# A decoder layer: the place of one PSUM copy in ScalarE's order

### What is the reference?

```python
def _mhsa(X, ln_g, ln_b, Wq, bq, Wk, bk, Wv, bv, Wo, bo):
    Xn = (X - mu) * jax.lax.rsqrt(var + EPS) * ln_g + ln_b
    Q = split_heads(Xn @ Wq + bq)
    K = split_heads(Xn @ Wk + bk)
    V = split_heads(Xn @ Wv + bv)
    scores = jnp.einsum('bhqd,bhkd->bhqk', Q, K) / jnp.sqrt(jnp.float32(D_HEAD))
    scores = jnp.where(causal, scores, jnp.float32(-jnp.inf))
    A = jax.nn.softmax(scores, axis=-1)
    AV = jnp.einsum('bhqk,bhkd->bhqd', A, V)
    AV = AV.swapaxes(-2, -3).reshape(X.shape[:-1] + (D_MODEL,))
    return AV @ Wo + bo
...
x = _layernorm(x + attention(x))
x = _layernorm(x + long_convolution(ctx, ctx, x))
x = _layernorm(x + mlp_and_experts(x))
```

### What does the change do?

In ScalarE's loop over the tiles, `values_out(b)` moves from the end of the turn to a place between the two halves of `high_cols(b + 1)`, which is split into two functions for it. No instruction is added or taken away.

```diff
-            def high_cols(b):
+            def high_keys(b):
                 nc.scalar.copy(kT_hi[:, b % 2, :, :], kT[:, b % 2, :, :]).then_inc(s["kT_hi_ready"], 1)
+
+            def high_queries(b):
                 nc.scalar.copy(qT_hi[:, b % 2, :, :, :].rearrange("p c e t -> p (c e t)"),
                                qT[:, b % 2, :, :, :].rearrange("p c e t -> p (c e t)")).then_inc(s["qT_hi_ready"], 1)
...
-            high_cols(0)
+            high_keys(0)
+            high_queries(0)
...
                 conv_out(2 * b + 1, 1)
                 if b + 1 < B:
-                    high_cols(b + 1)
+                    high_keys(b + 1)
+                values_out(b)
+                if b + 1 < B:
+                    high_queries(b + 1)
                 if b + 2 < B:
                     norm_cols(b + 2)
                     norm_high(b + 2)
-                values_out(b)
```

### What did one profiled run look like?

How to read it: one execution, slowest core, us unless ns; L and a number is a source line. 1 busy time by engine, 2 the same in 40 slices (tenths; PEclk the granted TensorE clock), 3 DMA queues, 4 the chain that set the end, 5 groups by cost and what they waited for, 6 DMA issues and landing times.

```text
span 262.4 us, 5628 instructions
## 1 busy us (share of the span) xinstructions
PE 234.7 (89%) x2128; PEld 192.5 (73%) x2128; DVE 190.8 (73%) x474; ACT 125.5 (48%) x297; POOL 141.4 (54%) x208
## 2 busy tenths in 40 slices
PE   8588697979797979878699999999999999999991
PEld 2464485857676766547699998888888688999991
DVE  4287857687669675548979953899999985777644
ACT  1453657666675857466246277544385423111100
POOL 3348629394757657597568889012325664333211
PEclk9999999999999999999889999999999999999997
DMA  6994000000000003560000000000000000000001
GB/s 179 386 348 121 2 0 5 2 0 2 0 2 2 1 2 129 217 219 0 2 0 1 2 0 4 1 0 0 2 0 0 1 2 0 20 22 21 22 22 58
DMA packets 9210, 11.84 MB, mean 45 GB/s; under 512 B 864, under 2 KB 8032, under 8 KB 9184
## 3 DMA queue, kind: packets, MB, share of 16 engines
q1 hardware_dynamic: 8896, 11.21, 12.7%
q10 hardware_dynamic: 288, 0.27, 0.5%
HBM read 10.43 MB, written 1.05 MB: 44 GB/s over the span
## 4 chain that ended last, share of the span: by engine, by line
PE 71%; DVE 10%; ACT 8%; POOL 5%; issue 4%; DMA 1%; POOLq 0%; DVEq 0%; ACTq 0%
PE ps L1136 10%; PE ps L1137 10%; PE ps L1135 10%; PE ps L1270 9%; PE ps L1348 8%; PE ps L1145 6%; PE ps L1257 3%; PE ps L1220 2%; ACT xnT L558 2%; PE ps L1236 2%; PE ps L1243 1%; POOL pT L436 1%; PE ps L1368 1%; PE ps L1396 1%; PE ps L1458 1%
## 5 line engine op out<-in xcount | busy, mean ns | idle before, releaser
L436 POOL TENSOR_SCALAR_AFFINE_SELECT pT<-pT 128x512 f32<-128x512 f32 x32 | 24.1, 778 | 35.4 <-ACT pT L597 35.4
L1270 PE MATMUL ps<-kv,toep 128*128 128x288 f32 x96 | 30.0, 422 | 0.5 <-ACT Y L610 0.5
L525 POOL TENSOR_TENSOR hT_lo<-gs,hT_hi 128x512 fp32r<-128x512 f32 x9 | 12.2, 1352 | 30.1 <-ACT hT_hi L724 30.1
L610 ACT COPY Y<-ps 128x320 f32<-128x320 f32 x32 | 14.4, 448 | 25.1 <-PE ps L1270 25.1
L842 DVE TENSOR_REDUCE negmax<-ps 128x4 bf16<-128x512 f32 x32 | 19.8, 681 | 1.4 <-PE ps L1194 1.4
L597 ACT ACTIVATE pT<-ps 128x512 f32<-128x512 f32 x32 | 17.3, 599 | 5.9 <-PE ps L1220 5.9
L1270 PEld LDWEIGHTS ps<-kv,toep 128*128 128x128 f32 x96 | 16.2, 189 | 5.0 <-issue 2.1
L719 ACT ACTIVATE gs<-ps 128x512 f32<-128x512 f32 x16 | 9.6, 599 | 19.6 <-PE ps L1137 19.6
L1135 PE MATMUL ps<-down_hi,hT_lo 128*128 128x256 f32 x64 | 18.2, 284 | 0.0
L520 POOL TENSOR_TENSOR rstd<-var,power 128x1 f32<-128x1 f32 x8 | 4.4, 550 | 25.4 <-DVE var L1089 25.4
L1136 PE MATMUL ps<-down_hi,hT_hi 128*128 128x256 f32 x64 | 18.0, 282 | 0.0
(11 more groups left out here) (215 smaller groups left out, 747.8 us busy)
## 6 DMA issues: line engine op xcount, KB each, us to landing
toep<-in_L_xattn_ssm_kernel SPq DMA_DIRECT2D x4, 512.0 KB, 9.3
kk<-in_ctx SPq DMA_DIRECT2D x1, 1152.0 KB, 9.4
gate_sb<-in_L_ffn_gate_w SPq DMA_DIRECT2D x1, 1024.0 KB, 4.8
up_sb<-in_L_ffn_up_w SPq DMA_DIRECT2D x1, 1024.0 KB, 8.4
down_sb<-in_L_ffn_down_w SPq DMA_DIRECT2D x1, 1024.0 KB, 5.7
out<-y_out SPq DMA_DIRECT2D x8, 128.0 KB, 1.7
x_sb<-in_x SPq DMA_DIRECT2D x1, 768.0 KB, 10.7
deT<-in_L_ffn_down_embed SPq DMA_DIRECT2D x1, 512.0 KB, 7.9
```

Source lines behind the costliest of these rows:

```text
L436: nc.gpsimd.affine_select(out=pT[:, r, :, :, :].rearrange("p t e q -> p (t e) q"), in_=pT[:, r, :, :, :].rearrange("p t e q -> p (t e) q") ...
L525: nc.gpsimd.tensor_tensor(hT_lo[:, m, 512 * g:512 * (g + 1)], gs[:, u % 3, :], hT_hi[:, m, 512 * g:512 * (g + 1)], ALU.subtract).then_inc( ...
L610: nc.scalar.copy(Y[:, c, h, :, :, WR:YW].rearrange("p b d i -> p (b d) i"), conv_ps.rearrange("p (b i) -> p b i", i=HD)).then_inc(s["Y_rea ...
L1270: last = M(conv_ps.rearrange("p (b n) -> p b n", n=NPR)[:, :, 0:NU], toep[:, h, d * P:(d + 1) * P], kv[:, h // 2 % 2, k, h % 2, :, :, :].r ...
```

### How fast was the old version?

| what | before |
|---|---|
| time, median of 3 runs (lowest, highest) | 265.7 us (265.39, 265.86) |
| the profiled execution, its time | 264.16 us |
| the profiled execution, its span | 262.4 us |
| TensorE matmul busy | 234.7 us (89%) |
| VectorE busy | 190.8 us (73%) |
| GpSimd busy | 141.4 us (54%) |
| ScalarE busy | 125.5 us (48%) |
| the chain that ended last, TensorE's share | 71% |
| idle time of TensorE that ended with the copy `values_out` | 9.5 us, 7 times of 8 |
| of it ahead of the transposes of tile 0 / tiles 1 to 5 | 2.06 us / 1.40 to 1.41 us each |

### Faster or slower?

New time over old: 0.9728, so faster.

| | before | after |
|---|---|---|
| time, median | 265.54 us (4 runs, 264.29 to 265.86) | 258.1 us (4 runs, 257.27 to 258.9) |
| ratio of after to before, 95% interval | | 0.9728 [0.9676, 0.9781] |
| the profiled execution: time, span | 264.16 us, 262.4 us | 258.9 us, 257.1 us |

The kernel is faster by 7.4 us in the medians. 259.0 us was forecast, with a range of 257.6 to 261.6.

The account below looks back on a forecast made before the run. TensorE was taken to bound attention, waiting 1.40 us per tile for ScalarE's copy, with VectorE the next limit. Gains of 4.2, 1.0 and 1.6 us sum to 6.8: 265.7 - 6.8 = 258.9, rounded to 259.0 us, range 257.6 to 261.6.

Parts of the forecast that it names:

- VectorE's row maxima cap the turns of tiles 2 and 4: Attention, after tiles 2 and 4: VectorE first adds skip weights, so only about 0.5 us each can be kept, 1.0 together.
- tile 6 and the last copy give nothing: End of attention: VectorE holds tile 6 anyway and the last copy has no work to overtake, so no gain.
- what comes behind attention shifts as a whole: Parts after attention: they start from its end, so they should move earlier by the full 6.8 us.
- just in time: Key projection in attention: scaled rows ready near 93.2 us, TensorE there at about 93.3, so no wait for them.
- a loss of 0.46 us: Tile 0: of the longer wait of 2.06 us only 1.6 kept as gain, because the scaled rows come late.
- the 6.8 of the forecast: Attention tiles: 4.2 us after tiles 1, 3 and 5, 1.0 after 2 and 4, 1.6 after tile 0.

### Why was the prediction right, and where its sum was off?

- The main cause: TensorE stood idle for 1.40 us (2.06 in the first tile) in each of six tiles, because ScalarE's copy of the value products out of PSUM was last in its group of work. Moved ahead of the high half of the queries and of the scaled rows (the normalised rows of the tile after next), the copy is hidden behind the next scores, but for 0.40 us in the first tile, and the six turns together took 69.98 us instead of 75.37, 5.39 us less. With ScalarE's new order kept and TensorE alone made to wait for the end of the group again, the kernel took 271.57 us (265.18 for the kernel before beside it), with turns longer than before, most of all where the clock fell: the gain is the wait, not the order.
- The Trainium skill, page "TensorE: Matmul & The Clock Gate", section "Architectural detail: the array is 16× 32×32, not 1× 128×128", says that ScalarE and VectorE take their instructions strictly in order. The rows of the kernel before agree: the copy's products were there at 91.42 us, and it ran at 92.98, behind work that nobody waited for just then.
- Right: VectorE's row maxima cap the turns of tiles 2 and 4. The forecast kept 0.5 us of the wait in each as gain; measured were 0.51 and 0.44, with TensorE waiting 0.55 us for the maxima. When the scaled rows came earlier still, only this wait grew, from 0.56 to 0.90 us, and the turn did not shrink.
- Right: tile 6 and the last copy give nothing, and what comes behind attention shifts as a whole. From the transpose of the last maxima to the start of the third cross sum (28 matmuls that add up the convolution's terms of the third sequence) it was 22.26 us before and 22.25 after.
- The step that was off: "just in time". The prediction let the key projection need the scaled rows about 1.9 us after the value products end, and had them ready after 1.8. The rows were ready after 1.88 us, but TensorE was there after 1.7: from the start of the transposes to that of the projection, with one convolution product between, it takes only 0.98 us, where the prediction had put about 1.2, and the trace of before already had this number (94.50 - 93.52). So the projection waited until 1.93 us; with its slower first matmuls (1.16 us against 1.05) this cost 0.35 us in each of tiles 1, 3 and 5, which kept 1.03 to 1.05 us instead of 1.4. In tile 0 a loss of 0.46 us was forecast for the late rows, and 0.74 was measured: 0.35 for the rows and the 0.40 of the copy's wait that was left, which was not foreseen. Putting the scaled rows ahead of the query high half gave just that back: the turns fell by 0.34 to 0.36 us in those four tiles and by no more than 0.02 in the others. Their sum is then 6.82 us below before, the 6.8 of the forecast: its sum holds where the rows are in time, though in tile 0 it is the copy's wait that takes the 0.4.
- That the total came out so near the forecast is luck: an effect that was not in it made up for the sum. The forecast's sum of the tiles was 1.4 us too high; with the tiles alone the time would have been 265.5 - 5.4 = 260.1 us, still inside the range. The medians differ by 7.4, 2.0 more than the tiles gave. The runs' mean granted clocks point to more drops of TensorE's clock in the kernel before: of its later runs those of 265.2 to 266.0 us had 0.98, those of 264.1 to 264.4 had 0.987 to 0.993, and the one of 262.73 had 0.996. In its profiled execution the clock stood at 0.50 during one sum of 28 matmuls in the cross stage, 4.99 us instead of 3.39; with its idle stretches there filled by matmuls that nobody reads, that sum took 3.39 us. Of 24 runs of before one took 262.7 us, 7 took 264.1 to 264.4, 12 took 265.2 to 266.0 and four 266.6 to 270.1; of 8 runs of after four took 257.2 to 257.4 and four 258.6 to 259.0. Lowest against lowest is 262.73 - 257.20 = 5.5 us, close to what the tiles gave.
- Open: why this drop came in the traces of before, of the kernel with TensorE held back and of the one with the scaled rows first, and fell on this sum in neither trace of after, although TensorE is idle as long and as often ahead of it in the second of those (1.10, 1.08 and 1.07 us). So 5.4 us are shown to be the change's own; whether the other 2 belong to it is not settled.

### What carries over to other kernels?

An instruction on an in-order engine that frees another engine belongs ahead of those that only prepare later work; the chain of waits shows it as a run of small pieces between two long stretches of the bottleneck engine (here ScalarE's from 90.92 to 93.47 us in the kernel before). But look which of the pieces pushed back is needed next: here one of them was, and it took 0.35 us of 1.40 again. Before forecasting the gain, take for every piece that is pushed back the start-to-start times of the consumer, not sums of durations: pipelined matmuls reach the next consumer sooner than their durations add up to (here 0.98 us, where the durations of 0.66 and 0.65 add up to 1.31). And for differences of one per cent, compare two traces stage by stage, with the granted clock beside each stage, before the whole difference is given to the edit.

### What did the runs show that was not expected?

A little more idle time went with a cost far above its own length. In the kernel in which TensorE was made to wait for the end of ScalarE's group again, it stood idle for 1.76 us instead of 1.40 in each turn, and the clock fell to one half after tiles 0 (there after 2.15 us), 2 and 4, and those turns were 1.7 to 2.0 us longer than before, while tiles 1, 3 and 5, with the same 1.76 us ahead of them, lost only 0.3 to 0.5. None of these turns had a drop in the trace of before, at 1.40 us (2.06 in tile 0). Whether the longer idle time brought the drops, or how the work fell in time, is not isolated.

The Trainium skill, page "TensorE: Matmul & The Clock Gate", section "What's actually happening", says that the number of matmuls at the low clock at the start of one kernel differs from run to run. That is of the start; the two traces of the changed kernel show the like further on: one has half clock at 8 and 114 us, the other none up to 160 us.
